# Cross-attention and quantised feed-forward: the opening reordered, with second-chunk work behind the first scores or maxima and clears on GpSimd

### Which function is being tuned?

```python
B, S, D = query.shape; H, Hd = 16, 8
q, k, v = proj(layernorm(x), Wq, bq), proj(ctx, Wk, bk), proj(ctx, Wv, bv)      # (B, H, S, Hd)
q = q * cos + rotate_half(q) * sin
k = k * cos + rotate_half(k) * sin
attn_w = softmax(einsum('bhqd,bhkd->bhqk', q, k) * Hd ** -0.5)
out = einsum('bhqk,bhkd->bhqd', attn_w, v).transpose(0, 2, 1, 3).reshape(B, S, D)
x = x + einsum('bsd,ed->bse', out, Wo) + bo
# qlinear: x and w rounded to integers by one scale per tensor (max |.| / 127), product + b, times both scales
h = gelu(qlinear(layernorm(x), w1, b1))       # hidden 512
x = x + qlinear(h, w2, b2)
```

### What was edited?

On VectorE the rope of the second keys and the statistics of the second chunk leave the place ahead of the first maxima: the statistics go behind the first query rows, the rope behind the first maxima and the third chunk's statistics. One key mask goes to ScalarE and one from ScalarE to GpSimd. Two of the three `v_blk` buffers are cleared by GpSimd. The bias product stands ahead of the first scores instead of behind them, and its addition ahead of the first maxima. TensorE turns the second chunk's input after `shift(0)` instead of before the first turned scores, and makes the second values behind the second scores instead of ahead of them. ScalarE takes the second turned chunk between the two first exponentials, and the second key bias after them. GpSimd adds the output bias to the first chunk in step 1 instead of step 0.

```diff
--- before.py
+++ after.py
@@ -150,6 +150,7 @@
         c_loaded = [sem(f"c_loaded{c}") for c in range(NCH)]
         zero_ready, masks_zeroed, v_zeroed, v_fixed, parts_zeroed, consts_ready = (
             sem("zero_ready"), sem("masks_zeroed"), sem("v_zeroed"), sem("v_fixed"), sem("parts_zeroed"), sem("consts_ready"))
+        v_zeroed_pool, v_fixed_pool = sem("v_zeroed_pool"), sem("v_fixed_pool")
         bias_psum, bvbc_ready, att_bias_ready = sem("bias_psum"), sem("bvbc_ready"), sem("att_bias_ready")
         wmax_ready, wmax_rows, wq_step, weights_quantized, sums_psum, b2_step, sums_copied, parts_made = (
             sem("wmax_ready"), sem("wmax_rows"), sem("wq_step"), sem("weights_quantized"),
@@ -291,10 +292,10 @@
                     pe.wait_ge(xT_copied, c + 1)
                 if c > 1 or (c and n == Q):
                     pe.wait_ge(roped_cos[1 - n], c if n == K else c + 1)
-                elif c:
-                    pe.wait_ge(roped_cos[K], 1)
                 if b == 5:
                     wait(pe, mT_copied, 2 * c - 2 if n == K else 2 * c - 1)
+                if n == Q and c == 1:
+                    pe.wait_ge(att_bias_ready, 1)
                 nc.tensor.matmul(bank[b], w_qk[n], cT[c] if n == K else xT[c % 2][:, :], start=True,
                                  stop=True).then_inc(proj_psum[n], 1)
 
@@ -355,7 +356,9 @@
             def turn_max(i):
                 pe.wait_ge(split_done, i + 1)
                 n, c = roped_in(min(i, NH - 3))
-                pe.wait_ge(roped_cos[n], c + 1)
+                pe.wait_ge(roped_cos[n], c + 1 if i else 1)
+                if i == 0:
+                    pe.wait_ge(att_bias_ready, 1)
                 if i >= NH - 2:
                     pe.wait_ge(wq_step, 1)
                 if i == NH - 1:
@@ -392,7 +395,7 @@
                 if i:
                     pe.wait_ge(res_ready, i)
                 else:
-                    pe.wait_ge(att_bias_ready, 1)
+                    pe.wait_ge(roped_cos[K], 2)
                 for t in range(2):
                     mm = nc.tensor.transpose(bank[7][:, 3 * t * P:(3 * t + 1) * P], att[i % 2][:, t, :], id_sb)
                 mm.then_inc(attT_psum, 1)
@@ -438,21 +441,23 @@
             turn_x(0, 3, 0)
             turn_x(0, 3, 1)
             project(Q, 0, 0)
-            project(K, 1, 5)
             values(0, 6, 0)
             values(0, 6, 1)
-            warm(WARM[1], 7)
+            project(K, 1, 7)
+            warm(WARM[1], 4)
+            pe.wait_ge(bvbc_ready, 1)
+            pe.wait_ge(roped_cos[K], 1)
+            nc.tensor.matmul(bank[5][:, 0:P], bv_bc[:, :], w_o, start=True, stop=True).then_inc(bias_psum, 1)
             for i in range(NH):
                 c = ahead(i)
                 score(i)
+                if i == 1:
+                    values(1, 4, 0)
+                    values(1, 4, 1)
                 if i:
                     weigh(i - 1)
                 else:
-                    pe.wait_ge(bvbc_ready, 1)
-                    nc.tensor.matmul(bank[7][:, 0:P], bv_bc[:, :], w_o, start=True, stop=True).then_inc(bias_psum, 1)
                     warm(WARM[2], 4)
-                    turn_x(1, 4, 0)
-                    turn_x(1, 4, 1)
                 if 0 < i and c < NCH:
                     if k_turn(i):
                         turn_x(c, 4, 0)
@@ -468,6 +473,9 @@
                 shift(i)
                 if i:
                     turn_att(i - 1)
+                else:
+                    turn_x(1, 4, 0)
+                    turn_x(1, 4, 1)
                 if c < NCH:
                     project(K if k_turn(i) else Q, c, 5)
                 if i == NH - 3:
@@ -492,9 +500,8 @@
                     if k_turn(i):
                         turn_x(c, 4, 1)
                     else:
-                        if i == 0:
-                            values(c, 4, 0)
-                        values(c, 4, 1)
+                        if i:
+                            values(c, 4, 1)
                 elif i > NH - 4:
                     turn_xn2(turned_early(i) + 1)
             def weigh_last(t, b):
@@ -618,7 +625,10 @@
 
             def place_v(c, b0):
                 act.wait_ge(v_psum, c + 1)
-                act.wait_ge(v_fixed, min(2 * c + 2, 6))
+                if c == 0:
+                    act.wait_ge(v_fixed, 2)
+                else:
+                    act.wait_ge(v_fixed_pool, min(2 * c, 4))
                 wait(act, pv_done, 2 * (c - 2))
                 for h in range(2):
                     half = slice(h * SEQ, (h + 1) * SEQ)
@@ -642,14 +652,12 @@
             bias_turned(Q, 0)
             act.wait_ge(mid_loaded, 16)
             nc.scalar.activation(sel_bf[:, :, :].rearrange("p x k -> p (x k)"), param("sel"), ACT.Copy).then_inc(consts_ready, 1)
+            mask(K, 1)
             mask(K, 2)
-            mask(K, 3)
             mask(Q, 0)
             mask(Q, 1)
+            place_v(0, 6)
             normalise(1, range(TPC))
-            place_v(0, 6)
-            bias_turned(K, 1)
-            take_x(1, 4)
 
             def copy_xnT(c):
                 act.wait_ge(xnT_psum, c + 1)
@@ -669,6 +677,10 @@
                     nc.scalar.activation(probs[i % 2][:, g:g + 2, :, :, :, :].rearrange("p g s t e q -> p (g s t e q)"),
                                          scores[:, g:g + 2, :].rearrange("p g n -> p (g n)"), ACT.Exp,
                                          scale=SCALE).then_inc(exp_done, 1)
+                    if i == 0 and g == 0:
+                        take_x(1, 4)
+                if i == 0:
+                    bias_turned(K, 1)
                 if i + 1 < NH and roped_in(i + 1)[1] < NCH:
                     bias_turned(*roped_in(i + 1))
                 c = ahead(i)
@@ -737,6 +749,18 @@
                 nc.gpsimd.memset(nmx_parts[u][:, :, :].bitcast(F32), 0.0).then_inc(parts_zeroed, 1)
             nc.gpsimd.memset(masked[1][0][:, 2:4, :], 0.0).then_inc(masks_zeroed, 1)
 
+            def zero_v(u):
+                nc.gpsimd.memset(v_blk[u][:, :, :, :], 0.0).then_inc(v_zeroed_pool, 1)
+                pool.wait_ge(v_zeroed_pool, u)
+                nc.gpsimd.memset(v_blk[u][0:SEQ, :, :, HD:HD + 1], 1.0).then_inc(v_fixed_pool, 1)
+                nc.gpsimd.memset(v_blk[u][SEQ:P, :, :, VC - 1:VC], 1.0).then_inc(v_fixed_pool, 1)
+                pool.wait_ge(v_fixed_pool, 2 * u)
+
+            def mask(n, l):
+                pool.wait_ge(rows_ready[n], 1)
+                nc.gpsimd.tensor_scalar(masked[n][0][:, l, :], rows[n][0][:, :], lanes[:, l:l + 1], 0.0, ALU.mult,
+                                        ALU.add).then_inc(mask_placed[n][0], 16)
+
             def moments_of(c):
                 tiles = slice(c * TPC, (c + 1) * TPC)
                 pool.wait_ge(stats1_ready, (c + 1) * TPC)
@@ -785,11 +809,15 @@
                 pool.wait_ge(rstd2_ready, i + 1)
                 nc.gpsimd.tensor_tensor(shift2[:, tiles], neg_mean2[:, tiles], rstd2[:, tiles], ALU.mult).then_inc(shift2_ready, 1)
 
+            zero_v(1)
             moments_of(0)
+            zero_v(2)
             pool.wait_ge(early_loaded, 16)
             by_sine(K, 0)
             by_sine(Q, 0)
+            mask(K, 3)
             moments_of(1)
+            moments_of(2)
             def split_bias():
 
                 b2, first = b2_bc[0:5, :], id_sb[0:5, 0:5]
@@ -827,11 +855,11 @@
                 if i == NH - 1:
                     split_bias()
                 pool.wait_ge(split_done, i + 1)
-                if i == 0:
-                    moments_of(2)
+                if i == 1:
+                    add_bias(0)
                 if i % 2 == 1 and (i + 5) // 2 < NCH:
                     moments_of((i + 5) // 2)
-                elif i % 2 == 0:
+                elif i % 2 == 0 and i:
                     add_bias(i // 2)
                 if i > 1:
                     moments2_of(i - 2)
@@ -985,19 +1013,18 @@
 
             zero_v(0)
             moments(0, 4)
-            zero_v(1)
             normalise_first()
             dve.wait_ge(early_loaded, 16)
             rope(K, 0, 5)
-            moments(4, 4)
             rope(Q, 0, 0)
             first_rows(K)
             mask(K, 0)
-            mask(K, 1)
-            first_rows(Q)
-            rope(K, 1, 5)
             dve.wait_ge(mid_loaded, 16)
             nc.vector.tensor_scalar(bv_bc[:, :], id_sb, 0.0, bv_sb, ALU.mult, ALU.add).then_inc(bvbc_ready, 1)
+            first_rows(Q)
+            moments(4, 4)
+            dve.wait_ge(bias_psum, 1)
+            nc.vector.tensor_tensor(att_bias[:, :], bank[5][:, 0:P], bo_bc, ALU.add).then_inc(att_bias_ready, 1)
             dve.wait_ge(parts_zeroed, 2)
             for i in range(NH):
                 n, c = roped_in(i)
@@ -1005,10 +1032,8 @@
                     rope(n, c, 5)
                 row_max(i)
                 if i == 0:
-                    dve.wait_ge(bias_psum, 1)
```

(3 more changed lines are left out.)

### What did one profiled run look like?

One profiled execution on the slowest core, in us unless ns is written; L12 is line 12 of the kernel. 1 busy time (PEld: TensorE's weight loads), 2 busy tenths in 40 slices (PEclk: granted clock), 3 DMA queues, 4 the chain that ended last, 5 costly groups with the idle time before them and its releaser, 6 DMA issues.

```text
span 181.9 us, 8323 instructions
## 1 busy us (share of the span) xinstructions
PE 159.7 (88%) x3513; PEld 109.6 (60%) x3514; DVE 158.5 (87%) x406; ACT 126.6 (70%) x192; POOL 105.0 (58%) x177
## 2 busy tenths in 40 slices
PE   7787999998998999999899999999998776568793
PEld 2244676785767767587687767867686431123583
DVE  5999896989889898998989779999597879998983
ACT  8568788295676948658676782774727789994891
POOL 3272796675757875685685556542886269100850
PEclk9999999999999999999999999999999999999999
DMA  5802232221131312303141011010000000000066
GB/s 182 266 0 70 80 117 78 90 77 59 66 109 42 92 46 76 106 31 105 46 150 61 20 47 46 21 58 7 4 4 4 2 0 0 4 0 0 0 229 236
DMA packets 6997, 11.95 MB, mean 66 GB/s; under 512 B 1392, under 2 KB 1904, under 8 KB 6960
## 3 DMA queue, kind: packets, MB, share of 16 engines
q1 hardware_dynamic: 6960, 11.42, 18.9%
HBM read 5.51 MB, written 2.10 MB: 42 GB/s over the span
## 4 chain that ended last, share of the span: by engine, by line
PE 52%; ACT 18%; DVE 16%; issue 7%; DMA 2%; ACTq 1%; POOL 1%; SPq 0%; DVEq 0%
ACT hidden L701 9%; PE banks L385 9%; PE banks L337 9%; PE banks L350 8%; PE banks L298 7%; DVE nmx L913 6%; PE banks L317 4%; ACT hidden L719 3%; PE banks L403 3%; PE banks L397 3%; DMA hidden<-in_ctxT 2%; PE banks L371 2%; ACT hidden L669 2%; PE banks L426 1%; PE banks L431 1%
## 5 line engine op out<-in xcount | busy, mean ns | idle before, releaser
L913 DVE TENSOR_REDUCE nmx<-banks 128x16 f32<-128x1024 f32 x32 | 37.7, 1219 | 8.0 <-PE banks L337 8.0
L669 ACT ACTIVATE hidden<-banks 128x1024 f32<-128x1024 f32 x32 | 31.0, 1021 | 10.9 <-PE banks L371 10.9
L385 PEld LDWEIGHTS banks<-v_blk,hidden 128*64 128x64 f32 x960 | 29.2, 138 | 5.8 <-issue 5.8
L385 PE MATMUL banks<-v_blk,hidden 128*64 128x18 f32 x960 | 30.7, 212 | 0.0
L350 PE MATMUL banks<-hidden,rows_k 32*64 32x128 f32 x1024 | 22.3, 280 | 2.5 <-DVE nmx L913 1.2
L337 PE MATMUL banks<-hidden,rows_q 32*64 32x256 f32 x512 | 18.0, 386 | 1.9 <-DVE rows_q L896 1.2
L1123 DVE TENSOR_REDUCE hmax<-hidden 128x1 f32<-128x1024 f32 (+1 forms) x17 | 18.4, 1148 | 1.0 <-ACT hidden L701 1.0
L350 PEld LDWEIGHTS banks<-hidden,rows_k 32*64 32x64 f32 x1024 | 15.0, 131 | 6.3 <-issue 4.8
L701 ACT ACTIVATE hidden<-banks,b1s,s 128x1024 f32<-128x1024 f32 (+1 forms) x17 | 18.0, 1184 | 0.2
L665 ACT ACTIVATE mT<-banks 128x128 bf16<-128x128 f32 x16 | 4.4, 277 | 19.0 <-PE banks L363 19.0
L431 PE MATMUL banks<-zeros 128*128 128x512 bf16 x50 | 14.5, 426 | 1.9 <-POOL lift L734 1.0
(11 more groups left out here) (156 smaller groups left out, 344.7 us busy)
## 6 DMA issues: line engine op xcount, KB each, us to landing
res<-in_x SPq DMA_DIRECT2D x8, 256.0 KB, 3.1
hidden<-in_ctxT SPq DMA_DIRECT2D x8, 256.0 KB, 3.1
hidden<-rows_q SPq DMA_DIRECT2D x30, 64.0 KB, 2.1
hidden<-rows_k SPq DMA_DIRECT2D x28, 64.0 KB, 2.2
out<-res SPq DMA_DIRECT2D x6, 256.0 KB, 2.5
late_sb<-in_late SPq DMA_DIRECT2D x1, 578.0 KB, 3.9
out<-res SPq DMA_DIRECT2D x4, 128.0 KB, 1.8
mid_sb<-in_mid SPq DMA_DIRECT2D x1, 385.0 KB, 5.5
```

The lines of the kernel that those rows point to most:

```text
L385: mm = nc.tensor.matmul(bank[6][e * SEQ:(e + 1) * SEQ, (t * PAIRS + j) * VC:(t * PAIRS + j + 1) * VC], probs[i % 2][:, j // 2, j % 2, t, e ...
L669: nc.scalar.activation(probs[i % 2][:, g:g + 2, :, :, :, :].rearrange("p g s t e q -> p (g s t e q)"), scores[:, g:g + 2, :].rearrange("p ...
L913: nc.vector.tensor_reduce(nmx[i % 2][:, g:g + 2, :].rearrange("p g x -> p (g x)"), scores[:, g:g + 2, :].rearrange("p g (x k) -> p (g x) k ...
```

### What were the times without the change?

| what | before |
|---|---|
| median of 3 runs | 184.74 us |
| the profiled execution's own time | 183.7 us |
| its span | 181.9 us |
| TensorE (PE) busy | 159.7 us, 88% |
| VectorE (DVE) busy | 158.5 us, 87% |
| ScalarE (ACT) busy | 126.6 us, 70% |
| GpSimd (POOL) busy | 105.0 us, 58% |
| chain that ended last | PE 52%, ACT 18%, DVE 16%, issue 7% |
| granted clock of TensorE | 1.00 |

### What was predicted before the run?

The prediction took an engine-changing chain (first query rows, maxima, their turned copy, exponentials) to bound the kernel where changed, then TensorE and VectorE nearly always busy. Loss 0.95 less gain 0.3, about 0.65 us longer: 185.4 us, range 183.8 to 186.8.

### What happened to the run time?

Run time went up by 1.2%.

The changed kernel takes 187.38 us (median of 5 runs, 185.98 to 188.67) beside 185.5 us for the kernel before in the same comparison. The ratio is 1.012, with a 95% interval of 1.0074 to 1.0166: about 2.2 us slower; one run of the kernel before, 187.38 us, was in a slower state and does not count in the ratio. The profiled execution took 188.67 us with a span of 186.8 us; it is the slowest of the five, so its span overstates the difference.

What follows compares the result with a forecast made beforehand.

Steps and rivals of the forecast that it cites:

- 0.95 us lost in the second step: Second values, 1.08 us of TensorE, move between second scores and first weighting; only 0.14 us of wait left there.
- hidden room: Strongest way to the other side: second-step TensorE idle time, hidden by the trace, fits the values: 183.8 us; faster 0.24.
- the gain in the opening: First exponentials some 0.9 us earlier, a 0.60 us copy between them; second scores at about 22.05 for 22.35: 0.3 us gained.

### Why was the prediction wrong?

The forecast was 185.4 us in a range of 183.8 to 186.8, 0.65 us over the time before, made of 0.95 us lost in the second step and 0.3 us gained in the opening. Measured were 187.38 us, about 2.2 us more than the kernel before (ratio 1.012). In the profiles the third scores started 2.08 us later: 0.94 us of it stood ahead of the second scores, 1.14 us in the second step.

**The main cause.** The second chunk's work comes too late for the only place where it was free, beside the first exponentials. With its values moved behind the second scores the second step grew from 7.67 to 8.81 us. The kernel before with that one move alone had a step of 8.82 us, its third scores 1.17 us later, and was 0.79% slower (0.53 to 1.05): TensorE had no hidden room for the values there. This term was forecast at 0.95 us and measured 1.14: the mechanism was right and the size short, because ScalarE's placing of the values and its normalising behind them, 0.47 us past TensorE's own work, also came onto the path. The forecast named them without adding them.

**The step that failed: the gain in the opening.** It was said that VectorE loses a mask and so starts the query rows near 12.7 us, and that the second scores start 0.3 us earlier. The query rows started at 14.21 us, the first maxima at 16.29 for 15.47, the second scores at 23.28 for 22.34: 0.94 us later. The masks and clears given to GpSimd were counted as free, but they run beside VectorE's tensor_scalar instructions and hold them up. The query rows also need GpSimd's sine part, which in the kernel before ended at 12.79 us, so a start near 12.7 was out of reach; and the spread of the bias, which the change puts ahead of them on VectorE, was left out of the sum. The 0.82 us by which the query rows came late are made of 0.59 us lost ahead of the mask, 0.39 gained by one mask less, and 0.62 for the spread:

- The four normalisations took 1.63 us for 1.12 beside the clear of the third buffer: the first ran from 6.23 to 7.28 us, where one had taken 0.34, and the clear ended at 7.21. With that clear moved they took 1.11. From there the delay went through projection and sine part: GpSimd's sine part ended at 13.38 us for 12.79.
- The one key mask left to VectorE took 1.30 us, from 12.36 us, since GpSimd's sine part ran to 13.38. The two masks of the kernel before had taken 1.70 us together beside the same sine part, the first 1.31 and the second 0.47. The forecast took off about 0.65 for one, but most of the time was the wait, which the one mask still had: leaving one out gave 0.4.
- The small spread of the bias took 0.72 us for 0.28 beside GpSimd's new key mask, and the query rows behind it started 0.62 us after it. With the new overlaps taken out it still moved them by about 0.2 us.

Moving only the clears to GpSimd in the kernel before made the first scores 0.36 us and the third ones 0.60 us later, and the kernel 0.5% slower (0.19 to 0.81). With the new overlaps taken out of the changed kernel the third scores started 0.60 us earlier; its median, 187.35 us, did not resolve that. The two parts alone, 0.79% and 0.5%, add up to 1.3% beside the 1.2% measured, and to 1.77 of the 2.08 us that the third scores had lost. The sum is a plausible account and not a proof: 0.24 of the 1.77 us is an unexplained gap, and the parts act on each other, as the values put back show below.

The Trainium skill, "SBUF — State Buffer", section "Who interferes with whom", says that GpSimd's only ports are VectorE's second pair, that a tensor_scalar of VectorE that uses both pairs and a GpSimd instruction lock each other out for a whole instruction, and that a tensor_reduce of VectorE never does. The traces agree: the normalisations took 1.63 us for 1.12 beside a clear, but the pair of maximum reductions took 2.36 us for 2.35 where the same clear was moved beside it, to 17.37 us.

**The late second input.** It added only 0.12 us to the second scores' delay, but it took away the place of the values. The statistics of the second chunk had filled VectorE's wait for the first query projection; behind the change VectorE idled there 1.14 us, and the later statistics made the second normalisation end at 19.72 us for 17.03. The forecast had that lateness and the copy of the second input between the two exponentials, but not its end: the projection that needs the copy ended at 23.35 us, after the exponentials (23.08). So with the values put back ahead of the second scores the third ones came at 32.15 us for 32.09. With statistics, turn and copy back as well they came at 31.92 us only. Two things stood behind that gate. The second key rope, still behind the maxima, held the projection until 21.54 us; and in the next step VectorE's subtraction in the split of the maxima took 1.05 us for 0.19 beside GpSimd's sum of the query rows, for which TensorE waited 0.53 us. Opening one gate does not show its price.

**What the forecast had right.** The first exponentials came closer behind the first scores, 5.67 us for 6.09, as the copy of the maxima no longer waited for that of the second input; the forecast had about 0.4 us for this too. The later steps gave nothing back: from the fifth step on they last 7.7 to 7.9 us in both kernels. The second key rows came at 25.13 us for 20.38 (4.75 us later, where 3.5 was forecast). The third scores did not wait for their transfers: they waited 0.24 us for the exponentials.

**Left open.** The third step lasted 8.43 us for 7.76 in the changed kernel, 8.17 to 8.42 in three variants of it, and 7.75 in the variant with the values back and in the kernel before with the values moved. In the changed kernel 0.45 us of it is a gap inside the shift product for which the profile shows no cause. The fourth step lasted 7.97 us for 7.69. Such a lump is not bound to this place: with the third buffer's clear moved the tenth step took 8.22 us for 7.76. No run isolated them. The 1.76 us that the profiled run lost at its end are mostly the clock (below). The mean clock over the span was 0.979 to 1.0 in runs of the changed kernel and of the kernel before alike. Of the changed kernel one run in five had the full clock and took 185.98 us; the two such runs of the kernel before that were taken beside the variant with the values put back took 184.36 and 184.6. Whether the change makes the clock fall more often was not tested.

### What carries over to other kernels?

Work that sits in an engine's wait, like statistics during a projection or values beside exponentials, costs nothing there; before moving it behind something, look for a wait of that length at the new place, and add what follows it on the other engines. Moving a clear or a mask from VectorE to GpSimd was not free while VectorE ran tensor_scalar: put it beside maximum reductions or beside VectorE's waits. An instruction that is long because of such an overlap has no wait in front of it in the profile, so compare its length with that of its like elsewhere. When one gate is undone and the time stays, read the next wait of that instruction before dropping the theory.

### What did the runs show of the hardware?

In these traces the tensor_scalars of VectorE that were held up by a GpSimd instruction ended 0.07 to 0.29 us after it, and one could be held twice in a row. The 128x128 spread of 0.28 us took 0.72 us beside one mask and 1.72 us beside a mask followed at once by a clear: it started at 12.79 us, the mask ended at 13.43, the clear at 14.43, the spread at 14.51. A tensor_tensor can be held too: the 128x32 subtraction of 0.19 us took 1.05 us beside GpSimd's 128x512 sum, starting at 27.48 us and ending at 28.53, where the sum ran from 27.23 to 28.49.

The clock of TensorE fell to 0.50 of full speed (1.2 of 2.4 GHz) in the profiled changed kernel: it was 1.00 up to 172.25 us, 0.50 from 172.50 to 179.00 and 1.00 again from 179.25. Just before it fell TensorE had run small products of the bias rows (171.18 to 172.21 us) and then waited 0.59 us for the closing product, which started at 172.80. Forty of its products took 4.45 us of the chain; in the kernel before, at full clock, forty took 2.70 us in its timeline, after the same small products and a wait of 0.60 us. In the six variants they took 3.88 to 4.04 us in four and 2.70 or 2.71 in two, each time after a wait of 0.59 or 0.60 us. So this wait alone does not decide whether the clock falls, and single runs of one kernel can differ by that much.
